# Attention layer: fewer halves of keys stashed, four buffers for fresh halves, the halves in their own order

### What is the reference?

```python
key = (features @ W_w + W_b).reshape(n, h, f_out)
s_dst = jnp.einsum('nhf,hf->nh', key, a_dst)
s_src = jnp.einsum('nhf,hf->nh', key, a_src)
e = leaky_relu(s_dst[dst] + s_src[src] + a_b, negative_slope=0.2)
m = segment_max(e, dst, num_segments=n)
e_exp = jnp.exp(e - m[dst])
denom = segment_sum(e_exp, dst, num_segments=n)
alpha = e_exp / denom[dst]
out = segment_sum(alpha[:, :, None] * key[src], dst, num_segments=n)
```

### What was edited?

44 halves are stashed in place of 50. The halves are attended in their own order, 0 to 100; a fixed pattern says which are fresh: 28 of the first 50, the same 28 of the next 50, and the last one. GpSimd gathers the 44 stashed halves, then 2 fresh ones, then the maxima, then the other 55 fresh ones. Fresh halves go through four buffers in turn, two in `hout` and two in `rows`, and wait for the messages of the fresh half four before. VectorE's loop of 25 rounds of 4 halves becomes a loop of 2 rounds of 50 halves; SyncE's loop is written out in full. The sums are the same in another order.

```diff
-STASHED = HALVES // 2
+TURNS = HALVES // 2
+STASHES = 22
+FRESH = [(i + 1) * (TURNS - STASHES) // TURNS > i * (TURNS - STASHES) // TURNS for i in range(TURNS)] * 2 + [True]
+FRESH_HALVES = [half for half in range(HALVES) if FRESH[half]]
+STASH_HALVES = [half for half in range(HALVES) if not FRESH[half]]
+STASHED = len(STASH_HALVES)
+AHEAD = 2
...
+        of_two = [sum(it % 4 == u for it in range(HALVES)) for u in (2, 3)]
+        fresh_keys = [(message[2], gathered[1][2], of_two[0] * 16 * HALF), (message[3], gathered[1][3], of_two[1] * 16 * HALF),
+                      (message[0], gathered[4][0], STASHES * 16 * HALF), (message[1], gathered[4][1], STASHES * 16 * HALF)]
...
+            for half in range(HALVES - 1):
+                sp.wait_ge(turned_hot_ready, half + 1)
+                if half + 2 < HALVES:
+                    rel_half(half + 2, half % 2)
+                if not FRESH[half] and STASH_HALVES.index(half) + 2 < STASHED:
+                    sp.wait_ge(msg_ready, half + 1)
+                    stash_half(STASH_HALVES.index(half) + 2, STASH_HALVES.index(half) % 2)
...
-            for half in range(STASHED):
-                if half >= 2:
-                    pool.wait_ge(stored[half % 2], half // 2 * 16)
-                keys_half(half, half % 2)
-
-            pool.wait_ge(prefix_stored, 16)
-            pool.wait_ge(ends_ready, 1)
-            for b in range(NB):
-                nc.gpsimd.indirect_dma_start(in_max[:, b, :], None, prefix_tab,
-                                             bass.IndirectOffsetOnAxis(ap=ends_i[:, b:b + 1], axis=0)).then_inc(in_max_loaded, 16)
-
-            for i in range(HALVES - STASHED):
-                if i < 2:
-                    pool.wait_ge(stored[i], 16 * (STASHED // 2))
-                else:
-                    pool.wait_ge(msg_ready, 2 * i - 3)
-                keys_half(STASHED + i, i % 2)
+            for n, half in enumerate(STASH_HALVES):
+                if n >= 2:
+                    pool.wait_ge(stored[n % 2], n // 2 * 16)
+                keys_half(half, rows[:, n % 2], gathered[4][n % 2])
+
+            for n, half in enumerate(FRESH_HALVES):
+                if n == AHEAD:
+                    pool.wait_ge(prefix_stored, 16)
+                    pool.wait_ge(ends_ready, 1)
+                    for b in range(NB):
+                        nc.gpsimd.indirect_dma_start(in_max[:, b, :], None, prefix_tab,
+                                                     bass.IndirectOffsetOnAxis(ap=ends_i[:, b:b + 1], axis=0)).then_inc(in_max_loaded, 16)
+                if 2 <= n < 4:
+                    pool.wait_ge(stored[n - 2], 16 * (STASHED // 2))
+                if n >= 4:
+                    pool.wait_ge(msg_ready, FRESH_HALVES[n - 4] + 1)
+                to, arrived, _ = fresh_keys[n % 4]
+                keys_half(half, to, arrived)
...
-            with dve.Fori(0, STASHED // 2) as j:
-                for s in range(2):
-                    attend(j * 4 + 2 * s, j * 2 + (STASHED + s), 0, gathered[4][s], (j + STASHED // 2) * (16 * HALF) + 16 * HALF, rows[:, s], more=j * 2 + s)
-                    attend(j * 4 + (2 * s + 1), j * 2 + s, 1, stash_in[s], j * 16 + 16, stash_rows[:, s], more=j * 2 + (s + 1))
+            with dve.Fori(0, 2) as j:
+                for i in range(TURNS):
+                    n = sum(FRESH[0:i]) if FRESH[i] else i - sum(FRESH[0:i])
+                    if FRESH[i]:
+                        keys, arrived, until = fresh_keys[n % 4]
+                        landed = j * ((TURNS - STASHES) // 4 * 16 * HALF) + (until + (n // 4 + 1) * 16 * HALF)
+                    else:
+                        keys, arrived, landed = stash_rows[:, n % 2], stash_in[n % 2], j * (STASHES // 2 * 16) + (n // 2 + 1) * 16
+                    attend(j * TURNS + i, i % 2, arrived, landed, keys, more=j * (TURNS // 2) + (i + 1) // 2)
```

More of the change, by code:

```diff
@@ L84 @@
 assert 0 < REST <= HALF and GROUPS * GB == NB
-assert STASHED % 2 == 0 and HALVES * HALF <= SLOTS
+assert STASHED == 2 * STASHES and STASHES % 2 == 0 and (TURNS - STASHES) % 4 == 0 and TURNS % 2 == 0 and HALVES == 2 * TURNS + 1 and HALVES * HALF <= SLOTS
 def gnn_kernel(nc, x, src, dst, etype, ew, w0, b0, w1, b1, gamma, beta, ws1, wn1, b21, ws2, wn2, b22,
@@ L510, in _ @@
                 sp.wait_ge(stored[p], 16 * (STASHED // 2))
-            rel_half(STASHED, 0)
-            rel_half(0, 1)
-            for s in range(2):
[L514 to L530, removed]
+                rel_half(p, p)
+            for n in range(2):
+                stash_half(n, n)
+            for half in range(HALVES - 1):
[5 more added lines that the diff above has]
+                    stash_half(STASH_HALVES.index(half) + 2, STASH_HALVES.index(half) % 2)
             sp.wait_ge(result_ready, 1)
@@ L571, in _, with keys_half @@
                                                  ).then_inc(gathered[1][it % 4], 16)
-            def keys_half(half, p):
+            def keys_half(half, to, arrived):
                 for k in range(HALF):
                     t = half * HALF + k
-                    nc.gpsimd.indirect_dma_start(rows[:, p, k, :], None, key_tab,
+                    nc.gpsimd.indirect_dma_start(to[:, k, :], None, key_tab,
                                                  bass.IndirectOffsetOnAxis(ap=idx_src[:, t:t + 1], axis=0)
-                                                 ).then_inc(gathered[4][p], 16)
+                                                 ).then_inc(arrived, 16)
@@ L707, in exp_half @@
                 nc.scalar.copy(prob_parts[:, p, :, 0], prob[:, p]).then_inc(first_part_ready, 1)
-            with act.Fori(0, STASHED) as j:
+            with act.Fori(0, TURNS) as j:
                 for p in range(2):
                     exp_half(j * 2 + p, p)
-            exp_half(2 * STASHED, 0)
+            exp_half(2 * TURNS, 0)
             root(5)
@@ L1182, in turned_hot, with attend @@
                 V.tensor_scalar(hot_t[:, p, :], rel_bc[:, p, :], iota_part[:, 0:1], None, ALU.is_equal).then_inc(turned_hot_ready, 1)
-            def attend(turn, half, p, arrived, count, keys, more=None):
+            def attend(turn, p, arrived, count, keys, more=None):
                 dve.wait_ge(half_done[4], turn + 1)
@@ L1188, in attend @@
                     last = V.tensor_tensor(onehot[:, p, k:k + 2, :], iota_row[:, None, :].to_broadcast([P, 2, P]),
-                                           rel_col[:, ds(half * HALF + k, 2), None].to_broadcast([P, 2, P]), ALU.is_equal)
+                                           rel_col[:, ds(turn * HALF + k, 2), None].to_broadcast([P, 2, P]), ALU.is_equal)
                 last.then_inc(onehot_ready[4], 1)
@@ L1194, in attend @@
                 dve.wait_ge(dest_vals_read, turn + 1)
-                V.tensor_tensor(z_slot[:], dest_vals[:, :, 0:H], edge_score[:, ds(half * HALF, HALF), :], ALU.add).then_inc(z_step, 1)
+                V.tensor_tensor(z_slot[:], dest_vals[:, :, 0:H], edge_score[:, ds(turn * HALF, HALF), :], ALU.add).then_inc(z_step, 1)
                 dve.wait_ge(z_step, turn * 3 + 1)
@@ L1224, in _ @@
                             p_self[:].rearrange("p b h -> p (b h)")[:, :, None].to_broadcast([P, NB * H, D // H]), ALU.mult)
-            with dve.Fori(0, STASHED // 2) as j:
-                for s in range(2):
-                    attend(j * 4 + 2 * s, j * 2 + (STASHED + s), 0, gathered[4][s], (j + STASHED // 2) * (16 * HALF) + 16 * HALF, rows[:, s], more=j * 2 + s)
-                    attend(j * 4 + (2 * s + 1), j * 2 + s, 1, stash_in[s], j * 16 + 16, stash_rows[:, s], more=j * 2 + (s + 1))
-            attend(2 * STASHED, HALVES - 1, 0, gathered[4][0], (STASHED + 1) * 16 * HALF, rows[:, 0])
+            with dve.Fori(0, 2) as j:
[7 more added lines that the diff above has]
+                    attend(j * TURNS + i, i % 2, arrived, landed, keys, more=j * (TURNS // 2) + (i + 1) // 2)
+            keys, arrived, until = fresh_keys[(len(FRESH_HALVES) - 1) % 4]
+            attend(2 * TURNS, 0, arrived, until + ((len(FRESH_HALVES) - 1) // 4 + 1) * 16 * HALF, keys)
             dve.wait_ge(half_done[4], 2 + HALVES)
@@ L1506, in _ @@
             pe.nop().then_inc(expanded, 1)
-            expand(0, blocks(STASHED), 0)
-            with pe.Fori(0, STASHED) as j:
-                ahead, now = blocks(j), blocks(j + STASHED)
+            expand(0, blocks(0), 0)
+            with pe.Fori(0, TURNS) as j:
+                ahead, now = blocks(j * 2 + 1), blocks(j * 2)
                 pe.wait_ge(dest_vals_read, j * 2 + 1)
@@ L1512, in _ @@
                 attend(j * 2, now, 0)
-                ahead, now = blocks(j + (STASHED + 1)), blocks(j)
+                ahead, now = blocks(j * 2 + 2), blocks(j * 2 + 1)
                 pe.wait_ge(dest_vals_read, j * 2 + 2)
@@ L1516, in _ @@
                 attend(j * 2 + 1, now, 1)
-            attend(2 * STASHED, blocks(HALVES - 1), 0)
+            attend(2 * TURNS, blocks(HALVES - 1), 0)
```

### What does the profiler show before the change?

The page is one execution under the profiler, slowest core; times in us unless marked ns, Lnnn a source line. Parts: engine busy times, 40 slices in busy tenths (PEclk is TensorE's granted clock), DMA queues, the critical chain, the costliest instruction groups (busy, mean ns, idle before and its releaser), DMA issues.

```text
span 3755.0 us, 74697 instructions
## 1 busy us (share of the span) xinstructions
PE 2675.5 (71%) x13590; PEld 2134.4 (57%) x13591; DVE 2885.4 (77%) x8565; ACT 1331.5 (35%) x3227; POOL 2252.3 (60%) x2263
## 2 busy tenths in 40 slices
PE   0799999999755666666666559794788711878774
PEld 0676776764334445455445448683778701767774
DVE  6899999991256888888888689305999922999998
ACT  0577777770004666666666210101000000222221
POOL 2688888880037777767777600002777777777773
PEclk9999999999886665665566679897665655777776
DMA  5233333338333444444444336362777743655553
GB/s 124 78 112 111 113 112 113 112 112 330 122 148 101 138 136 140 137 132 135 134 133 136 120 153 257 154 263 63 238 238 239 230 153 106 199 193 195 195 194 103
DMA packets 363614, 582.09 MB, mean 155 GB/s; under 512 B 63088, under 2 KB 285966, under 8 KB 357232
## 3 DMA queue, kind: packets, MB, share of 16 engines
q1 hardware_dynamic: 297736, 443.21, 34.9%
q0 software_dynamic: 53680, 109.61, 10.6%
q10 hardware_dynamic: 12144, 28.65, 2.0%
HBM read 368.84 MB, written 212.39 MB: 155 GB/s over the span
## 4 chain that ended last, share of the span: by engine, by line
DVE 29%; POOL 24%; issue 21%; PE 18%; DVEq 6%; DMA 1%; ACT 1%; SPq 1%; ACTq 0%; POOLq 0%
POOL arena L575 20%; DVE arena L915 5%; PE aux L1317 5%; DVE arena L878 4%; DVE T L1056 4%; PE acc L1411 4%; PE acc L1385 4%; DVE arena L907 3%; DVE arena L871 3%; PE acc L1295 2%; DVE arena L872 2%; POOL arena L569 2%; POOL hout L569 1%; PE acc L1372 1%; DVE arena L860 1%
## 5 line engine op out<-in xcount | busy, mean ns | idle before, releaser
L575 POOL DMA_INDIRECT arena<-key_tab,idx_src x808 | 817.9, 1012 | 712.7 <-DMA key_tab<-Y 455.6
L1396 PE MATMUL acc<-arena 128*128 128x200 f32 x3168 | 688.6, 353 | 41.0 <-DVE arena L878 32.4
L559 POOL TENSOR_SCALAR arena<-T,arena 128x128 f32<-128x128 f32 x594 | 605.1, 1028 | 152.4 <-PE acc L1396 119.5
L1396 PEld LDWEIGHTS acc<-arena 128*128 128x128 f32 x3168 | 509.0, 190 | 220.6 <-POOL arena L559 107.4
L569 POOL DMA_INDIRECT arena<-rel_tab,idx_rel x406 | 397.8, 980 | 379.7 <-DMA rel_tab<-T 241.4
L1317 PE MATMUL aux<-arena 128*128 128x200 bf16 x1584 | 312.0, 346 | 291.5 <-DVE arena L915 291.5
L569 POOL DMA_INDIRECT hout<-rel_tab,idx_rel x400 | 386.1, 965 | 142.0 <-issue 118.2
L915 DVE SCALAR_TENSOR_TENSOR arena<-arena,src_block,aux 128x200 f32<-128x200 f32 x792 | 333.0, 420 | 144.9 <-PE aux L1317 83.0
L1317 PEld LDWEIGHTS aux<-arena 128*128 128x128 bf16 x1584 | 169.8, 127 | 391.1 <-DVE arena L915 376.3
L674 ACT ACTIVATE arena<-cell_no,arena 128x128 bf16<-128x128 f16 x1191 | 384.8, 386 | 0.0
L1453 PE MATMUL acc<-s_src,arena 128*128 128x100 f32 x1612 | 315.3, 376 | 85.7 <-DVE arena L1106 80.1
(11 more groups left out here) (288 smaller groups left out, 3769.7 us busy)
## 6 DMA issues: line engine op xcount, KB each, us to landing
weight_tab<-arena SPq DMA_DIRECT2D x792, 100.0 KB, 1.7
count_tab<-arena SPq DMA_DIRECT2D x792, 100.0 KB
arena<-count_tab SPq DMA_DIRECT2D x24, 3200.0 KB, 10.5
arena<-rel_rows SPq DMA_DIRECT2D x101, 512.0 KB
arena<-lo_rows SPq DMA_DIRECT2D x100, 512.0 KB, 4.2
arena<-weight_tab SPq DMA_DIRECT2D x24, 1600.0 KB, 7.2
stash<-arena ACTq DMA_DIRECT2D x50, 512.0 KB
T<-stash SPq DMA_DIRECT2D x50, 512.0 KB, 3.6
```

The source lines that it names most:

```text
L559: nc.gpsimd.tensor_scalar(hot_key[:, w % HOTS, 1, :], cell_no[:, 0:P], key_col[:, 1, w:w + 1], weight_col[:, 1, w:w + 1], ALU.is_equal, AL ...
L575: nc.gpsimd.indirect_dma_start(rows[:, p, k, :], None, key_tab, bass.IndirectOffsetOnAxis(ap=idx_src[:, t:t + 1], axis=0)).then_inc(gather ...
L1396: last = M.matmul(acc[:, i % WSLOTS * 512:i % WSLOTS * 512 + CW], hot_key[:, i % HOTS, k, :], key_cell[:, i % HOTS, k, :], start=k == 0, s ...
```

### What were the times without the change?

| what | value |
| --- | --- |
| the profiled execution's own time | 3756.78 us |
| its span | 3755.0 us |
| busy in the span: PE, DVE, ACT, POOL | 2675.5, 2885.4, 1331.5, 2252.3 us |
| DVE busy in 3200 to 3300, 3300 to 3400, 3400 to 3500 us | 92.06, 91.65, 90.76 us |
| first gather of keys, first gather of maxima | 2601.8, 3125.9 us |
| pace of gathers, 3104 to 3157 us (DVE idle) | one per 1.25 us |
| prefix table (`prefix_tab`), 1612 KB: from issue to landing | 5.8 us |
| indirect gather, from issue to landing (median) | 2.5 us |
| first messages of the attention (DVE L1208) | 3171.18 us |
| granted TensorE clock, mean | 0.77 of full speed |

### What happened to the run time?

The kernel needs nearly the same time, 0.23% less.

The changed kernel takes 3749.63 us (median of 20 runs, 3747.12 to 3758.98), against 3758.93 us for the kernel before in the same sessions. The ratio is 0.9977, with a 95% interval of 0.997 to 0.9985: 6 to 11 us less, 9 us by the medians. Times inside a span come from one profiled execution of each kernel (3756.78 us before, 3751.24 us after). In the eight traces of this document the first gather of keys starts between 2597.3 and 2605.4 us, so a few us of a single trace's end say nothing of the change.

A forecast was written before the change was run, and what follows sets the result against it. GpSimd's unbroken 833 gathers were taken to bound the kernel: 3085 + 31 for the maxima + 440 at 1.35 gives 3710 us, against 3707, with the tail unchanged. Forecast 3759 us, range 3746 to 3775.

The forecast's parts named there:

- within 0.3%: Whole kernel: time stays within 0.3% of the kernel before, chance 0.66; faster by more 0.17, slower 0.17.
- Where the 37 us went: Start of attention: maxima near 3085 us, not 3125.9; VectorE starts some 40 us earlier, returned as its waits for keys.
- The two engines were level before: Attention before the change: GpSimd and VectorE nearly balanced, eight gathers taking 10.7 us per two halves; VectorE over 90% busy.
- eight gathers at its 1.33 us: GpSimd's gathers before the change: one costs 1.33 us, eight were said to take 10.7 us.
- its 546 us over 101 halves: VectorE's attention before the change, 3167 to 3713 us: 101 halves, said to take 5.3 us each.
- had no wait that could be removed: GpSimd's row of gathers: 833 still to issue, only issue before each after the table's wait; ends at 3710 us, against 3707.
- the old 1.35 us per gather: GpSimd behind the maxima: 440 gathers at 1.35 us, from 407 intervals in 550 us before the change.
- the 3116 us of its sum: Start of GpSimd's gathers behind the maxima: maxima from 3085 us, plus 31 us for them.
- a less crowded VectorE may shorten a few gathers: GpSimd's gathers: six halves less to stash and a less crowded VectorE may shorten a few; no size given.
- VectorE's lag and the tail: Kernel's end: VectorE's messages began about 1.5 us after keys landed; last half 3 us later to 1.5 earlier, tail unchanged.
- the wait for freed buffers: Start of the fresh halves: a short wait for freed buffers may cost 1 or 2 us.
- straight code that costs VectorE 1 us a half: VectorE's fifty-half loop body: fetching costs 1 us per half, VectorE ends near 3775 us, kernel about 3820; slower overall 0.17.

### Why was the prediction right, and where it missed?

The prediction said 3759 us, most likely no change beyond 0.3%; measured are 3749.63 us, 0.23% less, inside the range of 3746 to 3775. It said "within 0.3%", and a small gain is there: the interval of the ratio, 0.997 to 0.9985, leaves out 1. Main cause of so small an outcome: GpSimd issues 833 gathers in both kernels and waits for no other engine between them, and the last of them sets the end. Main cause of the 9 us: that row lost its periodic pauses with the four buffers, and its gathers took a little less.

**Where the 37 us went: right.** It said that GpSimd issues 833 gathers one behind the other in either order, so that an earlier start of the attention comes back as waits of VectorE for keys. The maxima's gathers start 36.7 us earlier, VectorE's waits for keys rose from 6.7 to 40.6 us, and the last gather starts only 4.8 us earlier. With the attention started another 23.5 us earlier the ratio to the kernel before stayed at 0.9977 and VectorE waited 60.9 us; with one gather in eight left out of the fresh halves the changed kernel fell by 46 us, to 3703.66 us, and VectorE no longer waited for keys.

**The two engines were level before: right.** One gather in eight left out of the fresh halves of the kernel before brought 7 us, not the 68 us that GpSimd was spared; it then waited 67.0 us for messages. So VectorE's limit lay some 7 us below the kernel's time. That GpSimd's lay no lower is shown by the changed kernel itself, in which VectorE had 37 us more room. Taking some 29 us of work from VectorE in the kernel before brought no gain either (14 us more), but there GpSimd's row grew by 17.5 us, so that run bounds it less well.

Two small figures of the prediction are off and enter nothing: eight gathers at its 1.33 us are 10.6 us and not 10.7, and its 546 us over 101 halves are 5.4 us a half, waits and jumps included, and not 5.3.

**GpSimd "had no wait that could be removed": the step that failed.** The prediction carried the old 1.35 us per gather into the new order and put the last gather at 3710 us; it started at 3702.2. Behind the maxima a gather now costs 1.325 us and not 1.351, some 11 us less over 439 intervals. Part of the miss was hidden, as this stretch began at 3120.4 us and not at the 3116 us of its sum; 2.3 us of that are a first gather that happened to start later. That term was mis-sized in two parts:

- About 5.4 us are pauses. They were in the old trace, 2.0 us each and 150 us apart, and the prediction put them down to straight code and kept them. They go with gathers that alternate between two buffers with two counters. With the maxima at once behind the stashed halves the kernel had no pause and 0.9977 of the time before; with, besides, the four buffers and counters put back to two, four pauses of 2.1 to 3.3 us returned, 112 gathers apart, and it took 3761.77 us, 1.0007 of the kernel before. So the gain needs the four buffers; the earlier maxima, the new order of the halves and the long loop body are worth nothing without them. Whether it is the buffers or the counters was not told apart, and what four buffers alone would bring to the kernel before was not run.
- About 6 us are gathers that took less themselves: at 38.1 us over 408 gathers, 440 would have had 41.1 us beyond 0.94 us each, and they had 34.9. The prediction named this ("a less crowded VectorE may shorten a few gathers") and put no price on it; VectorE was busy 80.7 to 93.8 us of each 100 between 3200 and 3600 us, against 90.8 to 92.4 before. That this is the reason was not isolated, and the part is not steady: with the maxima 23.5 us earlier it was 38.2 us over 456 gathers, at the same time of the kernel.

**VectorE's lag and the tail: right; the wait for freed buffers did not come.** Of VectorE's lag at most 1.5 us was to be won, and it was 0.8 us. The tail behind the last messages stayed at 43.1 us. The 1 or 2 us for freed buffers at the start are not in the trace: GpSimd waited for no buffer.

**The rival, straight code that costs VectorE 1 us a half: it did not.** In the two runs with fewer gathers, where VectorE never waited for keys, a half took 5.30 us in the body of 50 halves (529.5 us over 100 halves, its one jump back of 3.3 us included) and 5.36 us in the loop of 4 (535.7 us, its jumps included). The long body is not the source of the gain either: with it and two buffers the kernel took 3761.77 us, as above. A body of 20 halves put alone into the kernel before took 3763.16 us, 1.0005 of it, but its jumps cost VectorE 6 us more than those of the short loop.

### What carries over to other kernels?

Before moving work to start a stage earlier, find the engine whose instructions run without a wait from the stage before to the end: its row, counted in instructions times cost, is the floor, and an earlier start only turns into waits elsewhere. Where two engines are level, leave out a part of each one's work in turn and see which moves the time. Count an engine's periodic pauses as a term of their own, and ask what they go with; here they were about half of what the row of gathers lost. And test a lighter engine by a run before counting on it: here work taken from one of two level engines made the kernel 14 us slower.

### What did the runs show of the hardware?

- In rows of indirect gathers that alternate between two buffers and two counters, GpSimd pauses every 112 gathers for 1.6 to 4.8 us, with nothing that the profile shows to wait for. It does so in the stashing stage of all eight traces and in the attention wherever two buffers were used (in two places beside a wait for a store or for messages); with four buffers no pause stands in 440 or 456 gathers. It is no fetching of code as far as the trace shows: in the stashing stage of the kernel before the pauses end at 2752.6, 2897.9 and 3044.5 us, and the nearest instruction packets start at 2792.6, 2956.7 and 2997.7 us. What GpSimd waits for there stays open.
- A gather on GpSimd takes 0.94 us beside an idle VectorE. In the changed kernel, one that met the product of two 128 x 3200 SBUF operands (3.49 us on VectorE) took 3.70 us:

```profile
3127.34 3.49 DVE L1227 TENSOR_TENSOR Y<-Y,p_self 128x3200 f32<-128x3200 f32 x1
3127.93 3.70 POOL L578 DMA_INDIRECT arena<-key_tab,idx_src  x1 [0.30 <-issue]
```

  By the Trainium skill, "GPSIMD Engine Reference", section "1. Specifications", GpSimd shares its way to SBUF with VectorE and contends with VectorE's instructions that have two SBUF inputs or run in a two-port mode. The trace agrees: the gather ended 0.8 us behind the product (3131.63 and 3130.83 us), about as if it had only then begun its 0.94 us.
- Less work on VectorE can make GpSimd's gathers dearer: with a quarter of the one-hot comparisons left out, durations beyond 0.94 us went from 38.1 to 48.1 us and the three pauses from 5.5 to 12.6 us. The reason was not isolated.
- A jump back over a long loop body costs VectorE more than one over a short body: 2.9 to 3.3 us once for the body of 50 halves (four traces), 4.1 to 4.3 us each for the body of 20, 0.45 us each (10.9 us in 24) for the body of 4. The cost does not grow with the body from 20 to 50. At each of the long jumps an instruction packet of 8192 bytes starts 2.0 to 2.2 us before VectorE goes on (at 3402.2 us in the changed kernel). At the jump of the changed kernel:

```profile
3401.12 0.19 DVE L1221 TENSOR_TENSOR prob_parts<-prob_rest,prob_parts 128x32 bf16<-128x32 f32 x1
3404.24 1.43 DVE L1192 TENSOR_TENSOR arena<-iota_row,rel_col 128x256 f32<-128x256 f32 x4 [2.92 <-issue]
```

  By the Trainium skill, "Runtime: NRT & Kernel Launch", section "Instruction fetch mechanics", a taken branch to a page that is not held makes the engine fetch it before it can go on, while straight code is fetched ahead. The pauses at the long jumps with their packets (2.9 us here), and none inside the body, agree with it.
